# Gate and up products in five blocks of groups, each weight chunk loaded once a block

## The edit

The units go in five blocks. A block has some groups and some sp; within it each sp is done by its groups in turn, and each chunk is loaded once. Group 0 alone does sp 0 to 4 (20 loads, 20 slots); groups 0 and 1 do sp 5 to 9 (20 loads, 40 slots); groups 1, 2 and 3 do sp 0 to 4 (20 loads, 60 slots); groups 2 and 3 do sp 5 to 9 (20 loads, 40 slots); all four do sp 10 to 15 (24 loads, 96 slots). So there are 104 loads for 136, and the same 256 slots. Group 1 comes in at slot 24 as before, group 2 at slot 64 for 48, group 3 at slot 68 for 72. The casts of the down weights go four after every four loads from the third block on, where there were seven after every four loads of the last 40. The wait of a group on its `vT` stands at the first slot of every unit.

```diff
-K0 = 6
-UNITS = [(g, sp) for g in range(NG) for sp in range(K0)] + \
-        [(g, sp) for sp in range(K0, NSP) for g in range(NG)]
+BLOCKS = [((0,), range(0, 5)), ((0, 1), range(5, 10)), ((1, 2, 3), range(0, 5)),
+          ((2, 3), range(5, 10)), ((0, 1, 2, 3), range(10, NSP))]
+UNITS = [(g, sp) for gs, sps in BLOCKS for sp in sps for g in gs]
...
-LOADS = [4 * sp + r for g in range(NG) for sp in range(K0) for r in range(4)] + \
-        [4 * sp + r for sp in range(K0, NSP) for r in range(4)]
+LOADS = [4 * sp + r for _, sps in BLOCKS for sp in sps for r in range(4)]
 NL = len(LOADS)
-NLW = 4 * K0 * NG
+NL0 = 4 * len(BLOCKS[0][1])
+UNIT_LOAD = [i for i, gs in enumerate(gs for gs, sps in BLOCKS for _ in sps) for _ in gs]
...
-    if u < NG * K0:
-        return 4 * u + r
-    return NLW + 4 * ((u - NG * K0) // NG) + r
+    return 4 * UNIT_LOAD[u] + r
...
-            has_v = sp or qp % 4 or at(4 * g + 3, CV) <= t
+            has_v = at(4 * g + 3, CV) <= t
...
-            for m in range(NLW):
+            n = 0
+            for m in range(NL):
                 if 2 <= m < NWP + NE:
                     p.wait_ge(s_att, 3 * (m - 1))
                 load_w(m)
-            n = 0
-            for m in range(NLW, NL):
-                load_w(m)
-                if m % 4 == 3:
-                    for _ in range(7):
+                if m % 4 == 3 and m >= NL0 + 4 * len(BLOCKS[1][1]):
+                    for _ in range(4):
                         if n < 8 * NSC:
                             cast_wd(n)
                             n += 1
...
-                    if sp == 0 and r == 0:
+                    if r == 0:
                         t.wait_ge(s_vcp, 8 * (g + 1))
```

More of the change, by code:

```diff
@@ L150 @@
 V_AT = {i: q for q in range(NSLOT) for i, k in SCA[q] if k == V2}
-for _g in range(NG):
-    assert all(any(i == j for _q in range(4 * K0 * _g + 1) for j, _ in TEN[_q])
-               for i in range(4 * _g, 4 * _g + 4)), _g
+for _q in range(NSLOT):
+    _i = 4 * UNITS[_q // 4][0] + 3
+    assert any(i == _i for _p in range(_q + 1) for i, _ in TEN[_p]), _q
 NSC = 8
```

## What the kernel has to compute

```python
# x: (4, 4096, 2048) f32; weights 2048 x 8192 (gate, up) and 8192 x 2048 (down)
x = x + layernorm(attn(layernorm(x)))          # attn: x @ (Wr + Wc) + bias
#   Wr[i,j] = w0[i] * dv0**(j-i), Wc[i,j] = w1[j] * dv1**(j-i), for j >= i
v = layernorm(x)
h = silu(v @ w_gate) * (v @ w_up)
h = keep the 2 largest |h| of every 4 neighbours, else 0
x = x + layernorm(h @ w_down)
```

## The kernel as it stood

| | |
|---|---|
| three timed runs | 2833.62, 3336.5 and 3351.55 us |
| the profiled execution, its own time | 2839.82 us |
| span of its slowest core (core 3) | 2838.2 us |
| spans of the other cores | 2823.7 to 2834.0 us |
| TensorE busy with matmuls | 2678.2 us (94%) |
| VectorE, ScalarE busy | 945.9 us (33%), 574.2 us (20%) |
| TensorE idle for `vst`, the normed row | 117.2 us, all but 1.5 us before 126 us |
| granted TensorE clock, core 3 | 0.997 |

### One profiled run, no edit

One profiled execution on the slowest core, in us unless ns is written; L12 is line 12 of the kernel. 1 busy time (PEld: TensorE's weight loads), 2 busy tenths in 40 slices (PEclk: granted clock), 3 DMA queues, 4 the chain that ended last, 5 costly groups with the idle time before them and its releaser, 6 DMA issues.

```text
span 2838.2 us, 31002 instructions; the slowest of 8 cores (2823.7 to 2838.2 us)
## 1 busy us (share of the span) xinstructions
PE 2678.2 (94%) x12544; PEld 1219.5 (43%) x12544; DVE 945.9 (33%) x1058; ACT 574.2 (20%) x814; POOL 194.9 (7%) x374
## 2 busy tenths in 40 slices
PE   0399989999999999999999999999999999999997
PEld 0144434444444444444444444444444444444443
DVE  6988977323233232323323232331002001001002
ACT  5787765300000000000000000000002001001002
POOL 1011111111110110110100100000000000000000
PEclk9999999999999999999999999999999999999999
DMA  9699999999995945836737648226657557656632
GB/s 179 147 191 196 196 199 190 177 178 174 174 164 90 134 65 85 115 71 97 98 74 108 84 73 121 60 104 223 237 222 267 193 211 271 227 200 250 233 148 89
DMA packets 85885, 448.23 MB, mean 158 GB/s; under 512 B 9456, under 2 KB 9456, under 8 KB 69488
## 3 DMA queue, kind: packets, MB, share of 16 engines
q0 software_dynamic: 53280, 210.26, 47.3%
q1 hardware_dynamic: 32464, 235.98, 23.1%
HBM read 556.83 MB, written 100.66 MB: 232 GB/s over the span
## 4 chain that ended last, share of the span: by engine, by line
PE 86%; DMA 5%; ACT 3%; DVE 3%; issue 2%; ACTq 0%; POOL 0%; SPq 0%; DVEq 0%; POOLq 0%
PE ps L549 31%; PE ps L526 27%; PE ps L529 27%; DMA wpk<-gu 5%; ACT junk L711 1%; DVE S L605 1%; ACT junk L709 0%; DMA xt<-x 0%; DMA dvb<-dv 0%; DVE S L616 0%; DVE S L612 0%; DVE S L593 0%; DVE S L599 0%; DVE xt L627 0%; ACT sg L797 0%
## 5 line engine op out<-in xcount | busy, mean ns | idle before, releaser
L526 PE MATMUL ps<-vT,wpk 128*128 128x512 bf16 x4096 | 1555.3, 380 | 26.8 <-DMA wpk<-gu 17.6
L529 PE MATMUL ps<-vT,wpk 128*128 128x512 bf16 x4096 | 1555.1, 380 | 0.0
L549 PE MATMUL ps<-wdb,hsb 128*128 128x512 bf16 x4096 | 884.2, 379 | 0.0
L526 PEld LDWEIGHTS ps<-vT,wpk 128*128 128x128 bf16 x4096 | 401.4, 98 | 516.5 <-issue 38.1
L549 PEld LDWEIGHTS ps<-wdb,hsb 128*128 128x128 bf16 x4096 | 400.8, 98 | 483.3
L529 PEld LDWEIGHTS ps<-vT,wpk 128*128 128x128 bf16 x4096 | 401.3, 98 | 481.5 <-issue 3.0
L642 DVE TENSOR_TENSOR h<-sg,ps 128x512 bf16<-128x512 f32 x256 | 175.9, 687 | 1011.0 <-ACT sg L797 1008.9
L797 ACT ACTIVATE sg<-ps 128x512 f32<-128x512 f32 x256 | 152.8, 597 | 1341.9 <-PE ps L529 1341.6
L843 DVE BATCH_NORM_STATS2 st6z<-zb 128x6 f32<-128x512 f32 x64 | 43.2, 690 | 691.9 <-ACT zb L825 691.8
L449 POOL DMA_DIRECT2D wpk<-gu x272 | 143.8, 533 | 1627.2 <-PE ps L529 1545.7
L825 ACT COPY zb<-ps 128x512 f32<-128x512 f32 x64 | 37.0, 583 | 715.3 <-PE ps L549 715.3
(11 more groups left out here) (56 smaller groups left out, 731.4 us busy)
## 6 DMA issues: line engine op xcount, KB each, us to landing
wpk<-gu POOLq DMA_DIRECT2D x272, 512.0 KB, 28.9
wdb<-wdc SPq DMA_DIRECT2D x64, 2048.0 KB, 8.2
hsd<-h SPq DMA_DIRECT2D x64, 512.0 KB, 9.9
wdc<-wd POOLq DMA_DIRECT2D x64, 512.0 KB, 33.3
hsb<-hsd SPq DMA_DIRECT2D x32, 1024.0 KB, 11.1
xt<-x SPq DMA_DIRECT2D x16, 1024.0 KB, 13.0
yd<-xt SPq DMA_DIRECT2D x16, 1024.0 KB, 11.0
yb<-yd POOLq DMA_DIRECT2D x16, 1024.0 KB, 19.1
```

The costliest lines, as they stand in the source:

```text
L526: t.matmul(gp[q % 3], wp[:, 256 * k:256 * k + 128], mv, start=(k == 0), stop=(k == KT - 1), skip_group_check=True)
L529: mm = t.matmul(pp[q % 3], wp[:, 256 * k + 128:256 * k + 256], mv, start=(k == 0), stop=(k == KT - 1), skip_group_check=True)
L549: mm = t.matmul(z, hsb[sc][:, c * G + rt * 128:c * G + rt * 128 + 128], wdb[n % NWB][:, c * HD + q * 512:c * HD + q * 512 + 512], start=(s ...
```

## Forecast, written ahead of the run

The prediction took TensorE, busy 94% of the span, to bound the kernel before and after. From 2833.6 us it took 17.6 us of chunk waits and 3 us of clock, giving 2813 us; predicted 2814 us, range 2803 to 2829 us.

## On the chip

Faster: a run takes 0.81% less time than it did.

| us | before | after |
|---|---|---|
| timed runs compared | 2833.62, 2837.55 | 2812.54, 2813.04 |
| the other timed runs | 3336.5, 3351.55 | 3198.68, 3219.29 |
| median of all four | 3087.03 | 3005.86 |
| profiled execution, its own time | 2839.82 | 2813.04 |
| span of its slowest core | 2838.2 (core 3) | 2811.5 (core 5) |

In two of the four runs of either kernel the time was 14 to 18% longer, and the two after the change had a lower granted TensorE clock on the cores of one die or both (0.86 to 0.91), so only the other runs are compared from here on. Their ratio is 0.9919, with a 95% interval of 0.989 to 0.9948. The forecast was 2814 us, with a range of 2803 to 2829 us; the compared runs lie inside it, and the median of all four, 3005.86 us, does not.

The account below looks back on a forecast made before the run.

Parts of the forecast that it names:

- 17.6 us of chunk waits: Between 250 and 700 us, TensorE's 11 waits for 1 MB chunks, 17.6 us in all, were expected to go entirely.
- the time is reckoned from 2833.6 us: Whole kernel: the forecast started at 2833.6 us and took off 17.6 and 3 to give 2813 us.
- the small waits of TensorE for ScalarE, 4.2 us, stay: TensorE's small waits for ScalarE, 4.2 us in the profile before, were expected to remain after the change.
- a chunk has 28.9 us to its landing in the full stretch: Where DMA is full, a chunk was said to land in 28.9 us, below the five-slot lead of 34.6 us.
- The sum of 2813 us: Whole kernel: 2833.6 less 17.6 of chunk waits and 3 of clock, given as 2814 us.
- TensorE bounds the kernel and the change can only fill its gaps: Whole kernel: TensorE, busy 94% of the span, keeps all its products; only its idle time between them can be regained.
- the 117.2 us ahead of the first product stay: Before the first product, the 117.2 us wait for the normed row, first four tiles' attention chain, was expected unchanged.
- up to 3 us of clock go with the gaps: In one stretch, a TensorE clock of 0.97 was said to cost up to 3 us, which should go.
- the earlier casts cost nothing: Casts start earlier but behind their sp's loads, so they were expected to stay off the path.
- The route to about 2860 us: Shared sp: casts and four-load bursts collide, chunks 3 us late, or a group's rows late; chance 0.03 of over 2% slower.

## Looking back

### Why the forecast held in the runs compared, and which of its steps failed

The main cause of the outcome: from about 300 to 500 us the kernel before loaded one 1 MB chunk for each slot of 6.9 us while the attention part moved x, y and h over the same DMA engines, and chunks came later than TensorE wanted them. They took 36.4 to 47.2 us to land (issued between 300 and 400 us) where five slots give 34.6 us. The change shares chunks between groups in that stretch, they land in 5.4 to 14.2 us, and 17.6 us of chunk waits go, with what hung on them. It is shown from both sides. Twenty loads put back there, in the new order, gave 2840.7 us and 19.1 us of chunk waits; halved data for 32 loads there, in the old order, gave 2812.3 us and none.

- That the time is reckoned from 2833.6 us, with nothing for times far above it: this step put the outcome outside the range. The sum started from the lowest of three times of the kernel before and had no term for the other two, 3336.5 and 3351.55 us, though both were known. After the change two of four runs took 3198.68 and 3219.29 us, and the median of all four, 3005.86 us, lies outside 2803 to 2829 us. What brings such runs on stays open; no experiment here varied it.
- That the small waits of TensorE for ScalarE, 4.2 us, stay: wrong, the term inside the sum that failed. They went, with 1.8 us more for VectorE that the sum left out. The steps of ScalarE and VectorE are put into fixed slots by a model of time without chunk waits, so late chunks can shift TensorE against them. With halved chunks in the old order, and every step in its old slot, these waits were gone as well, and with twenty loads put back in the new order they returned (2.5 us on the slowest core). That makes the full-size loads their cause; the shift itself was not followed step by step.
- That a chunk has 28.9 us to its landing in the full stretch, below the 34.6 us it is given: wrong. The number was a median over the whole kernel; the landing of the stretch itself was 41.1 us in the median. The conclusion for the kernel after held, as there the landings are far shorter, but the same comparison says that the kernel before had no wait for a chunk, which its 17.6 us of such waits belied.
- That the sum of 2813 us, given as 2814 us, came so near to 2812.5 and 2813.0 us is in part luck. The waits were read from the profiled execution, which took 2839.8 us, and subtracted from the lowest timed run, 2833.6 us. This start, 6.2 us low, nearly makes up for the 6.0 us of waits that went against the forecast: 2839.8 less the 26.7 us between the profiled spans is 2813.1 us. The forecast gain was 20.6 us.
- That TensorE bounds the kernel and the change can only fill its gaps: right. From the first down product on both spans take 900.4 us, and the compared runs went from 2833.6 and 2837.6 to 2812.5 and 2813.0 us.
- That the 117.2 us ahead of the first product stay: right, 117.4 us after (of these sums 1.5 us before and 2.1 us after come later).
- That all 17.6 us of chunk waits go: right, on all eight cores (they had 11.2 to 18.2 us each).
- That up to 3 us of clock go with the gaps: consistent, but not measured alone. Of the 26.7 us between the two spans 17.6 are chunk waits and 6.0 waits for ScalarE and VectorE; the 3.1 us left include the clock. It was 0.93 of full speed from 350 to 400 us before and 1.00 there after, while from 300 to 350 us it was 1.00 before and is 0.97 after, on the slowest core, behind a wait of 2.1 us for a normed row. An estimate from these shares of 50 us is 3.5 us lost before and 1.5 us after, so 2 us of gain.
- That the earlier casts cost nothing: right, with little to spare. From 550 to 700 us, with casts under way, chunks take 27.9 us in the median and 31.2 us at most, against the 34.6 us of the shortest lead, and TensorE is busy 100% of that stretch. With the twenty loads put back, where the casts joined late chunks, they came with 2.8 us of chunk waits.
- The route to about 2860 us, in which bursts and casts collide or a group comes late: no such wait stands in the trace after. The groups came in without one.

The Trainium skill, page "Perfetto Trace Analysis", section "Identifying the Most-Contended Engine", says to judge DMA by HBM utilization, as the occupancy of the 16 DMA engines misleads. On the occupancy this case agrees: from 550 to 700 us, at a share of 1.03 in both, chunks landed after 28.8 us in the kernel before and after 11.6 us in the same kernel with 32 earlier loads halved. The rate that the profile gives for the same stretch, 173 and 171 GB/s, did not tell the two apart either. The Trainium skill, page "DMA: Bandwidth & Descriptors", section "Issuing engines are not separate DMA queues", says that transfers from different issuing engines run on the same 16 DMA engines and interleave. The rows fit it: the h stores, issued by SyncE, landed faster when GpSimd issued fewer chunks (median 9.9 us before, 8.2 us after).

### What to carry to other kernels

Where a load is issued a fixed number of slots ahead, compare that lead with the time to landing of the same stretch, never with a median of the whole kernel; here 34.6 us against 41.1 us was the whole matter, and 28.9 us hid it. A gap for data can cost more than its own length when other engines follow a fixed schedule: removing 17.6 us of chunk waits took 26.7 us off the profiled span, about 2 us of it by the clock. And traffic need be cut only where it makes a stream late, here where loads and attention traffic overlap: 32 of 136 loads made half as large gave all that 104 loads in place of 136 gave.

### What the runs showed of the hardware that was not expected

A busy share of the DMA engines at its top does not tell whether they are behind. With one chunk a slot and a share of 1.03, chunks issued from 550 to 700 us landed after 10.0 to 15.0 us where 32 earlier loads had been halved, and after 24.8 to 32.1 us in the kernel before. The reading that fits is a backlog, built up while attention traffic came on top. It had not drained by 800 us, over 260 us after the last tile's transposes at 534 us: chunks issued from 750 to 800 us still took 22.6 to 29.6 us, at a share still of 1.03. It cost nothing by then, as the landings stayed under the lead of 34.6 us.
